# Residual and layer norm of the last stage: addition by TensorE, statistics and normalisation read from PSUM

### What does this kernel compute?

```python
topk_val, topk_idx = jax.lax.top_k(gate_scores, 2)
topk_val = topk_val / (topk_val.sum(axis=-1, keepdims=True) + EPS)
comb = (jax.nn.one_hot(topk_idx, E) * topk_val[..., None]).sum(axis=-2)
for e in range(E):
    a, b = jnp.split(jnp.einsum('btd,hd->bth', x, W1[e]) + b1[e], 2, axis=-1)
    g = a * jax.nn.sigmoid(b)
    eo = jnp.einsum('bth,dh->btd', g, Wo) + bo
    out = out + eo * comb[..., e:e + 1]
...
h = _layernorm(h + out, axis=-1)      # (h - mean) / sqrt(var + 1e-5)
```

### Which lines change?

Four PSUM tiles ps_cy instead of two. `down` begins with a float32 product of the identity with h, which opens the sum in ps_cy, and the twelve bf16 products add to it. VectorE's addition and its semaphore are gone: the statistics read ps_cy, and ScalarE's normalisation reads ps_cy instead of h. `down` waits for the normalisation of the tile four before, instead of the addition two before.

```diff
--- before.py
+++ after.py
@@ -1921,10 +1921,10 @@
         shift = [sb(f"c_shift{u}", [P, 1]) for u in range(2)]
         neg_half = S["neg_half"]
         ps_m = [S["ps"](f"ps_cm{u}", [P, FF], F32, c) for u in range(2)]
-        ps_y = [S["ps"](f"ps_cy{u}", [P, DIM], F32, c) for u in range(2)]
+        ps_y = [S["ps"](f"ps_cy{u}", [P, DIM], F32, c) for u in range(4)]
         s = {n: S["sem"](n) for n in (
             "c_g_in0", "c_g_in1", "c_g_in2", "c_g_in3", "c_first", "c_mixed", "c_mT_done", "c_mT_hi", "c_mT_lo",
-            "c_down", "c_res", "c_var", "c_eps", "c_rstd", "c_final", "c_out0", "c_out1")}
+            "c_down", "c_var", "c_eps", "c_rstd", "c_final", "c_out0", "c_out1")}
         rows = G["g_rows"][1:1 + 2 * TOKENS, :].rearrange("(ch t p) f -> p t ch f", ch=2, p=P)
         out_rows = out.rearrange("(t p) d -> p t d", p=P)
 
@@ -1963,13 +1963,13 @@
                         wait(act, s["c_down"], t - 2)
                         nc.scalar.copy(mT_hi[1 - u][:, :], ps_m[1 - u][:, :]).then_inc(s["c_mT_hi"], 1)
                     if on(t - 3, N):
-                        normalise(t - 3, 1 - u, 2 * four + place // 2 - (1 if place % 2 else 2))
-
-                def normalise(t, u, pair):
+                        normalise(t - 3, (place - 3) % 4, 2 * four + place // 2 - (1 if place % 2 else 2))
+
+                def normalise(t, place, pair):
+                    u = place % 2
                     wait(act, s["c_rstd"], 2 * t + 2)
                     wait(act, s[f"c_out{u}"], 16 * pair)
-                    nc.scalar.activation(final[u][:, :], h[:, bass.ds(t, 1), :].rearrange("p a d -> p (a d)"),
-                                         ACT.Identity, scale=rstd[u][:, 0:1], bias=shift[u][:, 0:1]
+                    nc.scalar.activation(final[u][:, :], ps_y[place][:, :], ACT.Identity, scale=rstd[u][:, 0:1], bias=shift[u][:, 0:1]
                                          ).then_inc(s["c_final"], 1)
 
                 in_fours(act, step, N, 3)
@@ -1990,13 +1990,12 @@
                         nc.vector.tensor_tensor(mT_lo[1 - u][:, :], ps_m[1 - u][:, :], mT_hi[1 - u][:, :],
                                                 ALU.subtract).then_inc(s["c_mT_lo"], 1)
                     if on(t - 2, N):
-                        residual(t - 2, u)
-
-                def residual(t, u):
+                        statistics(t - 2, (place - 2) % 4)
+
+                def statistics(t, place):
+                    u = place % 2
                     wait(dve, s["c_down"], t + 1)
-                    nc.vector.tensor_tensor(h[:, t, :], ps_y[u][:, :], h[:, t, :], ALU.add).then_inc(s["c_res"], 1)
-                    wait_apart(dve, s["c_res"], t + 1)
-                    nc.vector.bn_stats(stats[u][:, :], h[:, t, :]).then_inc(s["c_var"], 1)
+                    nc.vector.bn_stats(stats[u][:, :], ps_y[place][:, :]).then_inc(s["c_var"], 1)
                     wait(dve, s["c_var"], 2 * t + 1)
                     wait_apart(dve, s["c_final"], t - 1)
                     nc.vector.bn_aggr(mv[u][:, :], stats[u][:, :]).then_inc(s["c_var"], 1)
@@ -2034,16 +2033,20 @@
                                                       ident[:, :])
                         ins.then_inc(s["c_mT_done"], 1)
                     if on(t - 1, N):
-                        down(t - 1, 1 - u)
-
-                def down(t, u):
+                        down(t - 1, (place - 1) % 4)
+
+                def down(t, place):
+                    u = place % 2
                     wait(pe, s["c_mT_hi"], t + 1)
                     wait(pe, s["c_mT_lo"], t + 1)
-                    wait(pe, s["c_res"], t - 1)
-                    split_matmul(nc, ps_y[u][:, :],
+                    wait(pe, s["c_final"], t - 3)
+
+                    nc.tensor.matmul(ps_y[place][:, :], ident[:, :],
+                                     h[:, bass.ds(t, 1), :].rearrange("p a d -> p (a d)"), start=True, stop=False)
+                    split_matmul(nc, ps_y[place][:, :],
                                  [(mT_hi[u][:, k * P:(k + 1) * P], mT_lo[u][:, k * P:(k + 1) * P]) for k in range(FC)],
                                  [(G["wo_hi"][:, k * DIM:(k + 1) * DIM], G["wo_lo"][:, k * DIM:(k + 1) * DIM])
-                                  for k in range(FC)]).then_inc(s["c_down"], 1)
+                                  for k in range(FC)], first=False).then_inc(s["c_down"], 1)
 
                 in_fours(pe, step, N, 1)
```

### Where does the old version spend its time?

The page is one execution under the profiler, slowest core; times in us unless marked ns, Lnnn a source line. Parts: engine busy times, 40 slices in busy tenths (PEclk is TensorE's granted clock), DMA queues, the critical chain, the costliest instruction groups (busy, mean ns, idle before and its releaser), DMA issues. The chain is left out here.

```text
span 1496.9 us, 38465 instructions
## 1 busy us (share of the span) xinstructions
PE 1256.6 (84%) x13824; PEld 906.7 (61%) x13825; DVE 1042.4 (70%) x2154; ACT 782.3 (52%) x1486; POOL 493.3 (33%) x610
## 2 busy tenths in 40 slices
PE   5799999995966568999999999999732899999576
PEld 3577777774233347887887888888621344444354
DVE  4888888885888646777777777777658344443587
ACT  3355555552955444555555555555411566665354
POOL 2233333331635301221212121121104566666223
PEclk9899999997965599999999999999965899999899
DMA  7020200000000365333344444333345233333674
GB/s 304 2 86 3 86 2 2 3 2 1 0 0 0 129 133 146 93 93 97 93 114 104 113 103 120 93 93 97 96 159 228 96 130 133 131 132 125 214 213 147
DMA packets 176273, 146.47 MB, mean 98 GB/s; under 512 B 139904, under 2 KB 149248, under 8 KB 174976
## 3 DMA queue, kind: packets, MB, share of 16 engines
q1 hardware_dynamic: 165904, 115.15, 26.3%
q0 software_dynamic: 9216, 28.32, 5.5%
q10 hardware_dynamic: 1008, 0.98, 0.2%
HBM read 91.47 MB, written 52.95 MB: 96 GB/s over the span
## 5 line engine op out<-in xcount | busy, mean ns | idle before, releaser
L1242 POOL TENSOR_TENSOR normed<-probs,inv 128x512 f32<-128x512 f32 x64 | 66.7, 1042 | 430.6 <-DVE inv L1326 430.6
L1341 DVE TENSOR_TENSOR oT_lo<-ps_o,oT_hi 64x256 bf16<-64x256 f32 x256 | 108.1, 422 | 97.2 <-ACT oT_hi L1207 94.6
L85 PE MATMUL ps_p<-h1T_hi,wqkv_hi 128*128 128x256 bf16 x512 | 141.9, 277 | 7.8 <-DVE h1T_lo L1271 6.4
L86 PE MATMUL ps_p<-h1T_lo,wqkv_hi 128*128 128x256 bf16 x512 | 141.1, 276 | 0.0
L87 PE MATMUL ps_p<-h1T_hi,wqkv_lo 128*128 128x256 bf16 x512 | 140.9, 275 | 0.0
L1801 ACT COPY ps_eu<-bias_e 128x1024 f32 x72 | 73.1, 1017 | 89.8 <-DVE g L1838 81.4
L1162 ACT COPY qkv<-ps_p 64x512 f32<-64x512 f32 x128 | 73.5, 575 | 88.3 <-PE ps_p L87 87.6
L1877 PE MATMUL ps_eu<-we_hi,xT_hi 128*128 x288 | 110.7, 384 | 6.6 <-issue 3.3
L1207 ACT CAST oT_hi<-ps_o 64x256 bf16<-64x256 f32 x256 | 93.7, 366 | 38.9 <-PE ps_o L1465 36.6
L1877 PE MATMUL ps_eu<-we_lo,xT_hi 128*128 x288 | 110.2, 383 | 0.0
L1877 PE MATMUL ps_eu<-we_hi,xT_lo 128*128 x288 | 110.2, 383 | 0.0
(11 more groups left out here) (287 smaller groups left out, 3740.5 us busy)
## 6 DMA issues: line engine op xcount, KB each, us to landing
value_rows<-v_tok SPq DMA_DIRECT2D x128, 128.0 KB, 2.5
v_in<-value_rows SPq DMA_DIRECT2D x32, 512.0 KB, 4.2
pair_g<-gated_rows SPq DMA_DIRECT2D x32, 512.0 KB, 4.4
patches<-patches_in SPq DMA_DIRECT2D x3, 3072.0 KB, 10.2
ew_f<-we_in SPq DMA_DIRECT2D x16, 512.0 KB, 4.2
expert_weights<-ew_hi SPq DMA_DIRECT2D x17, 256.0 KB, 2.0
expert_weights<-ew_lo SPq DMA_DIRECT2D x17, 256.0 KB, 2.4
qkv<-fold_in SPq DMA_DIRECT2D x2, 2048.0 KB, 19.0
```

The lines of the kernel that those rows point to most:

```text
L85: nc.tensor.matmul(out, sh, mh, start=first and k == 0, stop=False)
L86: nc.tensor.matmul(out, sh, ml, start=False, stop=False)
L1341: ins = nc.vector.tensor_tensor(lo[q, pp], src[64 * pp:64 * pp + 64, ip], hi[q, pp], ALU.subtract)
```

### How fast was the old version?

| | before |
|---|---|
| time, median of 3 runs | 1501.09 us (1500.44 to 1501.53) |
| profiled execution: time, span | 1498.66 us, 1496.9 us |
| busy, TensorE (PE) | 1256.6 us, 84% |
| busy, VectorE (DVE) | 1042.4 us, 70% |
| busy, ScalarE (ACT) | 782.3 us, 52% |
| busy, GpSimd (POOL) | 493.3 us, 33% |

### What was expected?

VectorE sets the last stage's pace; without the addition, TensorE and a two-tile ring just above it give about 2.53 us per tile. Saving 0.39 over 32 tiles is 12.5 us, 12 after filling and draining: 1489 us, between 1484 and 1495.

### Faster or slower?

Change in run time: -0.67%.

The kernel takes 1491.23 us (median; 1490.34 to 1492.03), against 1501.31 us before: 10.1 us less, a ratio of 0.9933 with a 95% interval of 0.9916 to 0.9950. The profiled execution took 1490.34 us, its span is 1488.4 us.

The account below looks back on a forecast made before the run.

Parts of the forecast that it names:

- The addition: Last stage, VectorE's row: removing the residual addition frees 0.51 us per tile, serial because the statistics wait for the sum.
- The statistics: Last stage, VectorE: reading PSUM, the statistics should take about the 0.43 us they take now.
- The identity product: Last stage, TensorE: 256 float32 columns cost 0.33 us judged by the transposes, or say 0.45 as a true product.
- A tile: Last stage: about 2.53 us from one c_mixed to the next, 0.39 less than the 2.92 before.
- two other limits: Last stage: TensorE at 2.4 to 2.5 us per tile and a two-tile ring at 2.48, just above VectorE's 2.41.
- VectorE's 2.41: Last stage: the time VectorE alone would need per tile once the addition is gone.
- TensorE with the product: Last stage: TensorE's 2.06 us per tile plus the identity product make 2.4 to 2.5 us, and 0.1 of issue gaps.
- a ring over two tiles: Last stage: c_rstd through GpSimd and ScalarE to c_first, then c_mixed to next c_rstd; 4.95 us for two tiles.
- Loads: DMA share rising from 0.76 towards 0.9 may lengthen some loads, but they are issued four tiles ahead.
- The way to the other side: Last stage: TensorE takes 2.92 us per tile or more, total 1501 to 1504 us; chances 0.04 within 0.2%, 0.03 slower.
- Filling and draining: Ends of the last stage: they keep a little of the 12.5 us gained over 32 tiles, leaving 12 us.

### Why was the prediction right?

The forecast was 1489 us, between 1484 and 1495; measured were 1491.23 us, 10.1 us less than before. The main cause is the one forecast: VectorE's addition, about half a microsecond per tile in an engine that runs its operations one after the other and sets the pace of the loop. With nothing but this addition put back, its result thrown away, the kernel took 1503.02 us, 1.0008 times the time of the kernel before measured beside it (0.9998 to 1.0017), and the distance from tile to tile went from 2.43 back to 2.92 us. The steps of the forecast one by one:

- The addition was to free 0.51 us of VectorE's row. In the steady stretch the distance fell by 0.49 us (2.92 to 2.43). Right.
- The statistics were to take as long when they read PSUM. They took 428 ns on average before and after. The Trainium skill, "VectorE: DVE Perf Modes", section "The TRN2 errata — SBUF-src ops pay a fixed extra latency per instruction", gives a VectorE operation that reads PSUM 120 fixed cycles against 58 from SBUF, an estimated 65 ns more at 0.96 GHz; the trace shows no such difference. For ScalarE the same table has 172 against 224 cycles, an estimated 43 ns less from PSUM; here the trace agrees roughly, 600 to 564 ns.
- The identity product was put at 0.33 to 0.45 us, from the float32 transposes. In the loop it held TensorE for 0.53 us, so it was mis-sized there, though at full clock it took as little as 0.43 in the steps outside the loop (1405.71 to 1406.14 below). It did not matter in the loop: without the product the kernel took 1490.13 us, 0.9923 times the time before (0.9906 to 0.9939) against 0.9933 with it (0.9916 to 0.9950), and the loop 2.51 us per tile against 2.55. Before the change TensorE had waited 37.1 us for c_mixed in this stage, 13.2 of them at its start, so 23.9 us in 30 other waits or 0.8 each; the product went into this time. The Trainium skill, "FP8 and Floating Point Precision", section "TensorE Precision Notes", says that true float32 takes four passes through the array; 4 x 256 columns at 2.4 GHz are an estimated 0.43 us, which agrees with the shortest products in the trace and is under the 0.53 of the loop.
- A tile was to take about 2.53 us, 0.39 less, from two other limits just above VectorE's 2.41: TensorE with the product, and a ring over two tiles that runs from VectorE's variance through GpSimd's root and ScalarE's normalisation and c_first back to VectorE, 2.48 us per tile. The loop's mean was 2.55, the mean before 2.99, so the gain there was 0.44. The number came out, but by luck: neither limit stood above VectorE's row. Without delay a tile takes VectorE's own 2.43; the mean is higher for the jump back of the loop (every fourth distance 2.74, and 3.22 before, which the forecast left out) and for one late store. TensorE was not a limit: with the statistics cut to 32 columns and four output tiles the loop ran at 2.38 us per tile with the product in. Nor was the ring: with the full statistics and four output tiles VectorE waited for c_first only four times between 1430 and 1475 us, three of them at the jump back, and the ring's leg from VectorE's c_rstd to the end of c_first, put at 2.56 us, took 2.34 where no jump lies in it.
- Loads were perhaps to be lengthened by the DMA share rising towards 0.9. The share rose to 0.90, but loads hardly held the loop (a load landed after 4.4 us in the median before and 4.6 after); stores did. With two output tiles, ScalarE waited 7.3 us in seven waits for stores to land, before the change never. One such wait made a distance of 3.53 us. With four output tiles the waits were gone and the kernel took 1490.77 us, a ratio of 0.9928 (0.9912 to 0.9945): no difference that the times can show.
- The way to the other side that was named, a product of 0.85 us or more or reads of PSUM that hold up TensorE's writes, so that TensorE takes the old 2.92 us per tile, did not come: TensorE kept up with tiles 2.43 us apart. Only one product, the first of the stage, took more than 0.85 us.
- Filling and draining were to keep a little of the gain. This term was mis-sized. Of 12.5 us over 32 tiles it was given 0.5. The drain gained 0.83 us in three tiles, 0.28 each, but the first eight tiles gained only 0.27 us, where 8 x 0.39 = 3.1 were counted. The loop made up for a part of that: it gave 8.80 us where 20 x 0.39 = 7.8 were counted. The stage opens with TensorE at half its clock, and there the identity product lies on the path:

```profile
1401.86 1.19 PE L2044 MATMUL ps_cy<-h,ident 128*128 128x256 f32 x2 [0.22 <-DVE mT_lo L1990]
1402.84 0.42 PE L85 MATMUL ps_cy<-wo_hi,mT_hi 128*128 128x256 bf16 x1
...
1405.71 0.60 PE L2044 MATMUL ps_cy<-h,ident 128*128 128x256 f32 x2
...
1406.14 0.27 PE L85 MATMUL ps_cy<-wo_hi,mT_hi 128*128 128x256 bf16 x1
```

These lines are from the timeline after the change: the first product takes 0.98 us, from 1401.86 to 1402.84, against 0.53 later in the loop. Between 1398 and 1402 us the granted clock was 0.50, which is the lower level of 1.2 GHz, between 1402 and 1406 us 0.61 on average, and from 1406 us on 1.00, which is 2.4 GHz; before the opening tile TensorE had stood still for 13.2 us. Further on in the fill VectorE waits for ScalarE. The same timeline shows the ring that leads there:

```profile
1406.61 0.97 POOL L2016 TENSOR_TENSOR c_rstd<-c_rstd,neg_half 128x1 f32<-128x1 f32 x1 [17.96 <-DVE c_rstd L2003]
...
1407.77 0.27 POOL L2019 TENSOR_SCALAR c_shift<-c_mv,c_rstd 128x1 f32<-128x1 f32 x1 [0.19 <-POOL c_rstd L2016]
...
1408.07 0.56 ACT L1972 ACTIVATE c_final<-ps_cy,c_shift,c_rstd 128x256 f32<-128x256 f32 x1 [1.58 <-POOL c_shift L2019]
...
1408.54 0.71 ACT L1959 ACTIVATE c_first<-pair_g,share 128x512 f32<-128x512 f32 x1
...
1409.28 0.75 DVE L1984 SCALAR_TENSOR_TENSOR c_mixed<-pair_g,share,c_first 128x512 f32<-128x512 f32 x1 [0.64 <-ACT c_first L1959]
```

GpSimd's root takes 0.97 us here, in the loop 0.55; normalisation, c_first and c_mixed follow one upon the other, and VectorE stands for 0.64 us. Distances of 2.22 and 2.83 us alternate in this part, 2.52 on average.

The starts of c_mixed divide the fill in two (one profiled execution each). The first three tiles took 6.93 us before, 7.96 after and 7.10 without the product, so the product costs the opening 0.9 us; with the statistics over 32 columns, taking the product out gave the same, 7.78 to 6.87. The five tiles behind them took 14.49 us before and 13.19 after, with the product or without it: 1.3 us gained where 5 x 0.39 = 1.95 were counted. With the statistics over 32 columns the short distances there fell to 2.12 us, while the long ones stayed at 2.83 to 2.84, so VectorE's row does not set the long ones. That the ring does is read from the waits; no run shortened it. One thing besides the change differs too: worked out from the mean granted clocks (0.60 between 1398 and 1402 us before, 0.61 between 1402 and 1406 us after, 0.87 between 1406 and 1410 us without the product), an estimated 4.6 us of the stage ran at the lower clock in the profile before, and 6.7 in the other two. The 0.17 us between 6.93 and 7.10 may be due to that.

### What carries over to other kernels?

Where one engine runs its operations serially and sets the pace, an operation moved to an engine with waiting time brings its whole place in the row, latency to the next operation included, as long as it fits into that waiting time. A row that shows an engine busy for 97% does not yet show that it sets the pace: take its work away and see whether the distance from tile to tile moves. A faster loop shortens the time that stores have to land; count the output buffers again, and expect the short fill at the start of a stage to gain less than the loop.

### What did the runs show of the hardware?

A float32 product of 128 x 128 with 256 columns occupied TensorE, from its start to the next product's, for 0.53 us in the loop and 0.43 to 0.51 us in the unrolled steps at a granted clock of 1.00, and for 0.98 us at 0.50; the bf16 products of the same size follow each other at 0.11 us. Why it takes longer in the loop was not tried. ScalarE's activation over 256 float32 columns took 564 ns from PSUM and 600 ns from SBUF, VectorE's statistics 428 ns on average from either. Over the stage a store of 128 KB landed after 3.9 us in the median and 5.3 us at most, with the DMA share between 0.85 and 0.90 in the loop; before, with the share at 0.76 in the stretch shown, the median was 3.4 us, and with short statistics and four output tiles, at 0.94, it was 4.1. GpSimd's power of 128 numbers took 0.55 us in the loop, and after the change 0.96 to 0.97 us in every other tile of the unrolled steps ahead of it (spans on this engine are rough).
